# A two-layer token tower on one core: steps per unit handed out by the loads of the tower

## The chip, the cores and the metric

One core of a Trainium2 chip runs the whole kernel. The metric is the device time of one execution in microseconds (us). The engines are TensorE (PE in the profile, its weight loads PEld), VectorE (DVE), ScalarE (ACT), GpSimd (POOL) and SyncE (SP); DMA engines move data.

## The reference, cut to what matters

The input is 8 sequences of 512 tokens with 64 features. Layer 0 embeds four integer features, adds an attention over all 4096 tokens, and then a causal attention of 8 heads over blocks of 512 tokens, whose keys and values come from a product-key memory: for each token and head the 16 best of 4096 rows of a table, weighted by a softmax. Layer 1 is a gated selective scan in both directions over a sequence, and a mixture of 8 experts with the best 2.

```python
sim = jnp.einsum('pbnhd,pkhd->pbnhk', q, pk_keys)
scores, idx = jax.lax.top_k(sim, PK_TOPK)
...
final_scores, pk_idx = jax.lax.top_k(score, FINAL_TOPK)
final_scores = jax.nn.softmax(final_scores, axis=-1)
...
k = jnp.einsum('bnhk,bnhkd->bnhd', kv_scores, keys_table[ind])
v = jnp.einsum('bnhk,bnhkd->bnhd', kv_scores, values_table[ind])
...
h = h * dA + (dt_t * u_t)[..., None] * B_t[:, None, :]
y = jnp.einsum('bdn,bn->bd', h, C_t)
```

## The kernel before

A sequence is a batch b (0 to 7) of four tiles of 128 tokens. Each engine runs one long stream of instructions, in order, and the streams meet by semaphores. The order is written out by hand: every piece of work is a Python generator that gives its instructions in steps, the same steps for each engine, and `schedule` (line 374) calls them in one order for TensorE, ScalarE and VectorE.

The frame is the **unit**: one head of one tile. GpSimd gathers the 16 rows of a head (line 639, 16 indirect DMAs, three slots of rows), ScalarE multiplies each by its weight (line 1124, in four parts, `weigh`), and TensorE sums all sixteen by matmuls with the identity (line 745, `add_up`), ending the unit. Batch 0 gathers all 8 heads, 32 units. From batch 1 on only 5 heads are gathered (`GATHER`), so a batch has 20 units (`UNITS`), numbered 0 to 19 in this text.

Four lines of work are woven into the units of batch b, by a count of steps for each unit (`weave` and `batch`, lines 423 to 448):

- The **tower** (line 389) is the rest of the model: attention of tile 3 of batch b-1 (13 steps), the gates of the scan (10), direction 0 of the scan (7 steps that prepare, 18 with 16 scans of 512 columns on VectorE), attention of tile 0 of batch b, direction 1 (25 steps), the output (2), attention of tile 1, experts (12), attention of tile 2. `paced` gives each step a weight and fills the units evenly by it. By these weights the gates lie in units 2 to 4, direction 0 in units 4 to 7, attention of tile 0 in 8 and 9, direction 1 in 9 to 13, experts in 15 to 17.
- **Routing** (line 449): the choice of the 16 rows, mostly VectorE, 24 steps a tile: tile 3 of batch b+1, then a norm (3 steps) and tiles 0 to 2 of batch b+2, 99 steps a batch.
- The **rest of dense(b)** and the **start of dense(b+1)**. The three heads that are not gathered are computed over the whole table. `dense` has 16 preparing steps (`DENSE_PREP`) and 36 steps for each head, 124 in all. Preparing: 3 steps turn and split similarities, then 12 times VectorE builds a one-hot pattern (lines 1672 and 1676, two operations each, into one buffer, `one_hot`), and TensorE spreads it with 16 matmuls (line 808); the next build waits for these. Of a head's 36 steps, 32 are **chunk steps** of 128 table rows: TensorE sums (821, 829), ScalarE (1176), TensorE (831), ScalarE (1182), TensorE (839) by one step later each; the last four finish the head. In the text all 36 are called chunk steps when counted.

`DENSE_AT[b]` is the unit at which the preparing of dense(b+1) begins, and `DENSE_REST[b]` how many of the 124 steps of dense(b) are left for batch b. The preparing waits for all four tiles of route(b+1) (`dense_ready`) and for the last head of dense(b) (`v_sb`); attention of tile 0 of batch b needs those heads. A tile of route(b+2) may do four steps before the turned similarities of dense(b+1) are read (`sT_ps`), and twelve before its ranks are (`rank_ps`). The tables' chunks are loaded by SP, four buffers ahead, paced by `acc_ps`.

The counts per unit in batches 3 to 5 before: routing 4, 5, 5, 5, 5, then 3, 4, 4, 4 in the preparing units 5 to 8, then 5, 5, 6, 5, 6, 5, 6, 5, 6, 5, 6; rest of dense(b) 6, 7, 6, 7, 7; dense(b+1) 4 in each of units 5 to 8, then 6, 7, 7, 7, 7, 6, 7, 7, 7, 7, 7.

Of the kernel before, what the change touches and what calls it, by code (L numbers as in the profile page):

```python
# [16 lines left out]
B, S = 8, 512  # L17
# [41 lines left out]
UNITS0 = TPB * HEADS  # L59
UNITS = TPB * GATHER  # L60
DENSE_PREP = DENSE + TPB * DENSE + 1
HEAD_STEPS = CHUNKS + 4
DENSE_STEPS = DENSE_PREP + DENSE * HEAD_STEPS
PREP_UNITS = 4
DENSE_AT = [None, 7] + [5] * (B - 2)
DENSE_REST = [None, 56, 38] + [33] * (B - 3)


ROUTE_STEPS = 24
NORM_STEPS = 3  # L70
ROUTES_PREP = NORM_STEPS + ROUTE_STEPS // 2
WEIGH_AT = [0.0, 0.15, 0.3, 0.45]
TURN_AT = 0.2
ATTEND_STEPS = HEADS + 5
GATES_STEPS, OUT_STEPS, EXPERTS_STEPS = 10, 2, 12


DI, NST, RANK = 128, 16, 16
SOFTPLUS_STEPS = 7
# [13 lines left out]
def program(nc, A, out):  # L93
    ctx = ExitStack()
    with ctx:
# [159 lines left out]
        turn = gate[:, 2:4, :].rearrange("p a s -> p (a s)")  # L255
# [73 lines left out]
        def heads(b):  # L329

            return HEADS if opening(b) else GATHER
# [8 lines left out]
        def rows_in(b, j, hd):  # L340

            return 16 * TOPK * (unit(b, j, hd) // SLOTS + 1)

        def pairs(b):

            return (heads(b) + 1) // 2
# [27 lines left out]
        def schedule(eng, all_tokens, hand_over, sums, route_norm, route, dense, attend, gates, direction, mix_out, experts,  # L374
# [4 lines left out]
            def route_tile(t):  # L379
                yield from route(t // TPB, t % TPB)  # L380
# [8 lines left out]
            def tower(b):  # L389

                yield from attend(b - 1, TPB - 1, (ao_h, b * TPB - 1))
                yield from gates(b - 1)
                yield from direction(b - 1, 0, b * TPB)
                yield from attend(b, 0, (y_in, 2 * b - 1))
                yield from direction(b - 1, 1, b * TPB + 1)
                yield from mix_out(b - 1)
                yield from attend(b, 1, (m_done, b))
                yield from experts(b - 1)
                load_wg(b)
                yield from attend(b, 2, (y2_read, b * TPB))  # L400
# [10 lines left out]
            def evenly(steps, units):  # L411
                return [steps * (u + 1) // units - steps * u // units for u in range(units)]

            def paced(stages, units):

                weights = [w for steps, w in stages for _ in range(steps)]
                at, found = 0, [0] * units
                for w in weights:
                    found[int(at * units / sum(weights))] += 1
                    at += w  # L420
                return found

            def weave(lines, u, chores=()):

                turns = [((k + 0.5) / steps[u], i, None) for i, (_, steps) in enumerate(lines) for k in range(steps[u])]
                turns += [(at, len(lines) + k, chore) for k, (at, chore) in enumerate(chores)]
                for _, i, chore in sorted(turns, key=lambda x: x[0:2]):
                    if chore:
                        chore()
                    else:  # L430
                        next(lines[i][0])

            def batch(b, *lines):
                n = heads(b)
                for u in range(TPB * n):
                    j, hd = divmod(u, n)
                    chores = [(WEIGH_AT[q], lambda q=q: weigh(b, j, hd, q)) for q in range(len(WEIGH_AT))]
                    if u > 0 and hd % 2 == 0:
                        of = (b, j, hd // 2 - 1) if hd > 0 else (b, j - 1, pairs(b) - 1)
                        chores.append((TURN_AT, lambda: turn_kT(*of)))  # L440
                    chores.append((1.0, lambda: add_up(b, j, hd)))
                    weave(lines, u, chores)
                turn_kT(b, TPB - 1, pairs(b) - 1)

            def many(*stages):
                for stage in stages:
                    yield from stage

            def routing(b):

                yield from route(b + 1, TPB - 1)
                yield from route_norm(b + 2)
                for j in range(TPB - 1):
                    yield from route(b + 2, j)
# [13 lines left out]
            weights = []  # L468
            for i, (q, end) in enumerate(zip([2] + PARTS_BEFORE, PARTS_BEFORE)):
# [7 lines left out]
            n_routes = (TPB - 1) * ROUTE_STEPS + NORM_STEPS  # L477
            at = 20
            batch(0, (first_tower(), paced(weights, UNITS0)),
                  (first_routes, evenly(n_first, at) + [0] * (UNITS0 - at)),  # L480
                  (many(route_norm(2), *(route_tile(t) for t in range(2 * TPB, 3 * TPB - 1))),
                   [0] * at + evenly(ROUTES_PREP, PREP_UNITS) + evenly(n_routes - ROUTES_PREP, UNITS0 - at - PREP_UNITS)),
                  (dense(1, 0, DENSE_STEPS - DENSE_REST[1]),
                   [0] * at + evenly(DENSE_PREP, PREP_UNITS)
                   + evenly(DENSE_STEPS - DENSE_REST[1] - DENSE_PREP, UNITS0 - at - PREP_UNITS)))
            load_wg(0)
            turn = lambda i: (ATTEND_STEPS, 22 + 6 * i)
            halves = [(SOFTPLUS_STEPS, 20), (NST + 2, 29)]
            weights = [turn(3), (GATES_STEPS, 28), *halves, turn(0), *halves,
                       (OUT_STEPS, 20), turn(1), (EXPERTS_STEPS, 30), turn(2)]  # L490

            def dense_lines(b):
                at, n = DENSE_AT[b], DENSE_STEPS - DENSE_REST[b + 1] - DENSE_PREP
                return ((dense(b, DENSE_STEPS - DENSE_REST[b], DENSE_STEPS), evenly(DENSE_REST[b], at) + [0] * (UNITS - at)),
                        (dense(b + 1, 0, DENSE_STEPS - DENSE_REST[b + 1]),
                         [0] * at + evenly(DENSE_PREP, PREP_UNITS) + evenly(n, UNITS - at - PREP_UNITS)))

            for b in range(1, B - 2):
                at = DENSE_AT[b]
                batch(b, (tower(b), paced(weights, UNITS)),  # L500
                      (routing(b), evenly(ROUTE_STEPS, at) + evenly(ROUTES_PREP, PREP_UNITS)
                       + evenly(n_routes - ROUTES_PREP, UNITS - at - PREP_UNITS)),
                      *dense_lines(b))
                store(b - 1)

            b = B - 2
            batch(b, (tower(b), paced(weights, UNITS)),
                  (route(B - 1, TPB - 1), evenly(ROUTE_STEPS, DENSE_AT[b]) + [0] * (UNITS - DENSE_AT[b])),
                  *dense_lines(b))
            store(b - 1)  # L510

            last = attend(B - 1, TPB - 1, (ao_h, B * TPB - 1))
            batch(B - 1, (tower(B - 1), paced(weights[:-1], (TPB - 1) * GATHER) + [5, 5, ATTEND_STEPS - 10] + [0] * (GATHER - 3)),
                  (dense(B - 1, DENSE_STEPS - DENSE_REST[B - 1], DENSE_STEPS),
                   evenly(DENSE_REST[B - 1], DENSE_AT[B - 1]) + [0] * (UNITS - DENSE_AT[B - 1])),
                  (last, [0] * (TPB - 1) * GATHER + [0] * (GATHER - 2) + [2, 2]))
# [135 lines left out]
        def _(pe):  # L652
# [353 lines left out]
            def experts(b):  # L1006
# [19 lines left out]
                for j in range(TPB):  # L1026
# [4 lines left out]
                    for e in range(EXP):  # L1031
# [4 lines left out]
                yield  # L1036

            schedule(pe, all_tokens, lambda t, parity: None, (weigh, add_up, turn_kT), route_norm, route, dense, attend,
                     gates, direction, mix_out, experts, lambda b: None, lambda b: None)


        @block.scalar
        def _(act):
# [69 lines left out]
            def weigh(b, j, hd, q):  # L1113
# [3 lines left out]
                if q == 0:  # L1117
                    if hd == 0:
                        act.wait_ge(w_ready, t + 1)
                    act.wait_ge(landed[slot], rows_in(b, j, hd))  # L1120
                n = TOPK // len(WEIGH_AT)
                for k in range(n * q, n * q + n):
                    c = TOPK * hd + k
                    last = ac(rows[:, slot, k, :], rows[:, slot, k, :], ACT.Copy,  # L1124
                              scale=w_ring[:, t % RING, c:c + 1])
                if q == len(WEIGH_AT) - 1:
                    last.then_inc(weighed, 1)
# [174 lines left out]
            def experts(b):  # L1302
# [6 lines left out]
                for e in range(EXP):  # L1309
# [5 lines left out]
                    if e % 2 == 1:  # L1315
# [3 lines left out]
                yield  # L1319

            schedule(act, all_tokens, lambda t, parity: None, (weigh, add_up, turn_kT), route_norm, route, dense, attend,
                     gates, direction, mix_out, experts, load_wg, store)
            act.wait_ge(stored, 16 * B)
# [3 lines left out]
        def _(dve):  # L1327
# [495 lines left out]
            def experts(b):  # L1823
# [39 lines left out]
                for j in range(TPB):  # L1863
# [6 lines left out]
                    if j + 1 < TPB:  # L1870
# [4 lines left out]
                yield  # L1875

            schedule(dve, all_tokens, hand_over, (weigh, add_up, turn_kT), route_norm, route, dense, attend,
                     gates, direction, mix_out, experts, lambda b: None, lambda b: None)

# [46 lines left out]
```

## Time and profile before

| | us |
|---|---|
| median of 3 runs | 4867.54 (4859.14 to 4868.06) |
| profiled execution | 4863.36 |
| its span | 4861.6 |
| TensorE busy | 4049.6 (83%) |
| VectorE busy | 2883.2 (59%) |
| GpSimd busy | 2771.1 (57%) |
| ScalarE busy | 2533.7 (52%) |

The views by stage give, for each stretch of time, its length, the busy time of each engine with the number of its instructions, the granted clock of TensorE (1 is full speed), the busy share of the DMA engines and what they moved. The busy time of an engine is the union of its instructions. Engines overlap, so the shares don't add up. A unit's stretch runs here from the last matmul of line 745 of one unit to that of the next: batch 0 begins at about 226 us, batch 1 at 1023.6, and from there the batches end at 1576.9, 2112.3, 2638.1, 3170.0, 3699.6, 4197.7 and 4624.5. What follows is the last batch's scan and experts with nothing beside them.

### The profile page before, as it was taken

How to read it: one execution, taken by the hardware profiler on the slowest of the kernel's cores; microseconds unless marked ns; L12 is line 12 of the kernel's file. 1: busy time of each engine (PE TensorE's matmuls, PEld its weight loads, DVE VectorE, ACT ScalarE, POOL GpSimd, SP SyncE). 2: the span in 40 equal slices, each digit the busy share in tenths (PEclk: the TensorE clock that was granted, in tenths of full speed). 3: DMA queues.
4: the chain of work that ended last, by engine and by line, in shares of the span. 5: the costliest groups of instructions: out<-in, count | busy, mean ns of one | idle time of the engine just before them, and what ended most of it. 6: DMA issues, size and time to landing. Idle time of an engine off the chain costs nothing.

```text
span 4861.6 us, 66552 instructions
## 1 busy us (share of the span) xinstructions
PE 4049.6 (83%) x19163; PEld 2473.2 (51%) x19405; DVE 2883.2 (59%) x10548; ACT 2533.7 (52%) x6593; POOL 2771.1 (57%) x2774
## 2 busy tenths in 40 slices
PE   4698889998689959996799869996899789986756
PEld 3344455464456535564456545564556455644533
DVE  4476665347864488448864687449754852165165
ACT  1354444576456636664566536663666456655321
POOL 1277675456655656665665656565666666667600
PEclk9898899999899979998899889997999899988766
DMA  1021111122122212221222212221222122211200
GB/s 25 18 51 48 45 48 42 46 67 58 39 55 65 59 33 55 66 61 43 49 60 65 55 37 59 64 63 33 56 63 63 47 54 61 70 48 50 55 1 2
DMA packets 286888, 240.74 MB, mean 50 GB/s; under 512 B 237282, under 2 KB 237954, under 8 KB 286531
## 3 DMA queue, kind: packets, MB, share of 16 engines
q0 software_dynamic: 88064, 180.53, 14.6%
q1 hardware_dynamic: 190018, 46.55, 4.3%
q10 hardware_dynamic: 8448, 9.44, 0.6%
q8 instruction: 158, 2.59, 0.2%
q14 instruction: 200, 1.63, 0.1%
HBM read 235.25 MB, written 1.05 MB: 49 GB/s over the span
## 4 chain that ended last, share of the span: by engine, by line
PE 58%; DVE 25%; ACT 7%; DVEq 4%; issue 4%; POOL 1%; ACTq 0%; DMA 0%; POOLq 0%
PE bank L745 10%; PE bank L839 9%; PE bank L829 7%; DVE mwork L1793 4%; PE bank L711 4%; PE bank L699 4%; PE bank L882 3%; ACT rows L1124 3%; DVE mwork L1799 2%; PE bank L821 2%; PE bank L831 2%; PE bank L895 2%; DVE xzg L1747 2%; DVE mwork L1790 2%; PE bank L1032 2%
## 5 line engine op out<-in xcount | busy, mean ns | idle before, releaser
L639 POOL DMA_INDIRECT rows<-in_kv_table,ids_now x2752 | 2750.8, 1000 | 1772.7 <-issue 993.3
L1124 ACT ACTIVATE rows<-rows,w_ring 128x128 f32<-128x128 f32 x2752 | 871.9, 397 | 30.9 <-DMA rows<-in_kv_table,ids_now 28.4
L745 PEld LDWEIGHTS bank<-rows,idf 128*128 128x128 f32 x5504 | 686.1, 204 | 73.8 <-issue 68.6
L839 PE MATMUL bank<-weight,tab 128*128 128x512 f32 x1344 | 696.4, 600 | 11.3 <-ACT weight L1182 8.8
L745 PE MATMUL bank<-rows,idf 128*128 128x128 f32 x5504 | 691.3, 287 | 6.8 <-ACT rows L1124 1.8
L829 PE MATMUL bank<-part,pick 128*128 128x512 bf16 x1850 | 523.8, 387 | 54.4 <-ACT weight L1182 42.3
L1182 ACT ACTIVATE weight<-bank 128x512 f32<-128x512 f32 x672 | 398.1, 592 | 295.5 <-PE bank L831 292.8
L1176 ACT ACTIVATE away<-bank,away_from 128x512 bf16<-128x512 f32 x672 | 459.7, 684 | 5.9 <-PE bank L821 4.7
L1277 ACT ACTIVATE mwork<-dt,negA 128x512 f32<-128x512 f32 x256 | 184.5, 722 | 459.0 <-DVE mwork L1793 379.0
L1693 DVE TENSOR_REDUCE negmax<-bank 128x1 f32<-128x128 f32 (+3 forms) x256 | 122.9, 489 | 495.2 <-PE bank L883 492.4
L1131 ACT ACTIVATE k_now<-bank 128x64 f32<-128x64 f32 x172 | 38.4, 223 | 636.6 <-PE bank L745 636.6
L829 PEld LDWEIGHTS bank<-part,pick 128*128 128x128 bf16 x2016 | 191.4, 104 | 298.9 <-ACT weight L1182 122.6
L972 PE MATMUL bank<-mwork,idf 128*128 128x512 f32 x512 | 312.8, 700 | 26.1 <-DVE mwork L1799 24.6
L1793 DVE TENSOR_TENSOR_SCAN mwork<-mwork 128x512 f32<-128x512 f32 x256 | 313.6, 1225 | 24.5 <-issue 1.3
L711 PE MATMUL bank<-xzg 128*65 128x512 f32 (+2 forms) x576 | 275.2, 562 | 46.5 <-ACT xzg L1091 45.8
L839 PEld LDWEIGHTS bank<-weight,tab 128*128 128x128 f32 x1344 | 256.7, 192 | 109.1 <-ACT weight L1182 13.4
L882 PE MATMUL bank<-kT,qz 128*128 128x512 f32 (+3 forms) x512 | 207.6, 498 | 114.0 <-ACT prob L1229 80.5
L699 PE MATMUL bank<-mwork 128*128 128x512 f32 (+2 forms) x576 | 276.6, 564 | 1.1 <-issue 0.7
L821 PE MATMUL bank<-rank,pick 128*128 128x512 bf16 x650 | 251.6, 387 | 13.3 <-ACT val L1207 12.9
L1091 ACT ACTIVATE xzg<-bank 128x512 f32<-128x512 f32 (+2 forms) x288 | 157.0, 547 | 190.5 <-PE bank L699 190.1
L831 PE MATMUL bank<-away,minus_idb 128*128 128x512 bf16 x663 | 255.6, 386 | 0.2
L967 PE MATMUL bank<-bc,spread 128*128 128x512 bf16 x243 | 108.0, 445 | 164.8 <-DVE mwork L1790 160.1
(306 smaller groups left out, 6159.5 us busy)
## 6 DMA issues: line engine op xcount, KB each, us to landing
rows<-in_kv_table,ids_now POOLq DMA_INDIRECT x2752
tab<-in_kv_table SPq DMA_DIRECT2D x672, 64.0 KB
mwork<-in_W_gT ACTq DMA_DIRECT2D x8, 1024.0 KB
out<-h ACTq DMA_DIRECT2D x8, 128.0 KB, 2.3
xzg<-in_ids_by_feature SPq DMA_DIRECT2D x1, 512.0 KB, 3.7
eW<-in_L_ffn_W SPq DMA_DIRECT2D x2, 256.0 KB
wqpk<-in_L_ffn_Wq_pk SPq DMA_DIRECT2D x2, 128.0 KB
wq<-in_L_ffn_Wq SPq DMA_DIRECT2D x2, 128.0 KB
```

The source lines that it names most:

```text
L639: pool.indirect_dma_start(rows[:, slot, k, :], None, A["kv_table"], bass.IndirectOffsetOnAxis(ap=ids_now[:, parity, c:c + 1], axis=0),).th ...
L699: mm(bank[4 + j % 2][:, 0:w], fT_pad[:, P * j:P * j + P], fT_pad[:, P * lo:P * hi], start=True, stop=True).then_inc(score_ps, 1)
L711: mm(bank[7][0:D + 1, 0:w], f1[:, j, :], esc[:, j % 2, 0:w], start=(j == 0), stop=(j == TILES - 1)).then_inc(mixed, 1)
L745: last = mm(bank[0][:, 0:2 * D], idf[:], rows[:, slot_of(b, j, hd), k, :], start=(k == 0), stop=(k == TOPK - 1))
L829: mm(bank[2][:, :], pick[:, CHUNK * c:CHUNK * c + CHUNK], part[:, h, i, :], start=(i == 0), stop=False)
L831: mm(bank[2][:, :], minus_idb[:], away[:], start=False, stop=True).then_inc(L_ps, 1)
L839: mm(bank[3][:, :], tab[:, g % TABS, c % PER_TAB, :], weight[:, c % 2, :], start=(c == 0), stop=(c == CHUNKS - 1)).then_inc(acc_ps, 1)
L882: mm(ps[:, 0:P * (i + 1)], qz[:, u, :], kT[:, par, u // 2, 0:P * (i + 1)], start=True, stop=False)
L1124: last = ac(rows[:, slot, k, :], rows[:, slot, k, :], ACT.Copy, scale=w_ring[:, t % RING, c:c + 1])
L1176: ac(away[:], bank[1][:, :], ACT.Relu, bias=away_from[:, 0:1], scale=-AWAY).then_inc(away_in, 1)
L1182: ac(weight[:, c % 2, :], bank[2][:, :], ACT.Exp).then_inc(W_in, 1)
L1793: dve.tensor_tensor_scan(hst[:, way], dA[:, n % 2, way], dBu[:, way], 0.0, ALU.mult, ALU.add).then_inc(scanned, 1)
```

## The change

It changes how many steps of routing and of the dense heads stand in each unit; no instruction is added or taken away. The counts were even within a stretch. Now each tower stage carries two more numbers, its load on VectorE and on TensorE per step. `loads` adds them up per unit, and `fill` hands out steps so that tower plus steps reach one level: routing against the VectorE load at 1.65 a step, chunk steps against the TensorE load at 2.7 a step. The preparing takes 2 units in place of 4 and begins at unit 8 (in batch 7, which has none, the rest of the dense heads ends before unit 6), and `DENSE_REST` grows.

```diff
-PREP_UNITS = 4
-DENSE_AT = [None, 7] + [5] * (B - 2)
-DENSE_REST = [None, 56, 38] + [33] * (B - 3)
+PREP_FIRST, PREP_UNITS = 4, 2
+DENSE_AT = [None] + [8] * (B - 2) + [6]
+DENSE_REST = [None, 60, 52] + [48] * (B - 4) + [38]
+ROUTE_LOAD, CHUNK_LOAD = 1.65, 2.7
...
+ROUTES_FREE = NORM_STEPS + 4
...
+            def loads(stages, units, k):
+
+                steps = [(stage[1], stage[k]) for stage in stages for _ in range(stage[0])]
+                at, total, found = 0, sum(w for w, _ in steps), [0.0] * units
+                for w, load in steps:
+                    found[int(at * units / total)] += load
+                    at += w
+                return found
+
+            def fill(steps, load, each):
+
+                low, high = min(load), max(load) + steps * each
+                for _ in range(50):
+                    level = (low + high) / 2
+                    room = [max(0.0, level - x) / each for x in load]
+                    low, high = (low, level) if sum(room) > steps else (level, high)
+                done, found = 0.0, []
+                for x in room:
+                    found.append(round(done + x) - round(done))
+                    done += x
+                found[-1] += steps - sum(found)
                 return found
...
-            turn = lambda i: (ATTEND_STEPS, 22 + 6 * i)
-            halves = [(SOFTPLUS_STEPS, 20), (NST + 2, 29)]
-            weights = [turn(3), (GATES_STEPS, 28), *halves, turn(0), *halves,
-                       (OUT_STEPS, 20), turn(1), (EXPERTS_STEPS, 30), turn(2)]
+
+            turn = lambda i: (ATTEND_STEPS, 22 + 6 * i, 0.3 + 0.05 * i, 0.9 + 0.5 * i)
+            halves = lambda more: [(SOFTPLUS_STEPS, 20, 1.8, 0.4), (NST + 2, 29, 2.4 + more, 1.8)]
+            weights = [turn(3), (GATES_STEPS, 28, 1.2, 0.9), *halves(0.5), turn(0), *halves(0.0),
+                       (OUT_STEPS, 20, 0.2, 1.1), turn(1), (EXPERTS_STEPS, 30, 1.1, 2.2), turn(2)]
+            tower_dve, tower_pe = (loads(weights, UNITS, k) for k in (2, 3))
+
+            def route_fill(b):
+
+                at, to = DENSE_AT[b], DENSE_AT[b] + PREP_UNITS
+                return (fill(ROUTE_STEPS + ROUTES_FREE, tower_dve[:at], ROUTE_LOAD) + [1] * PREP_UNITS
+                        + fill(n_routes - ROUTES_FREE - PREP_UNITS, tower_dve[to:], ROUTE_LOAD))
 
             def dense_lines(b):
                 at, n = DENSE_AT[b], DENSE_STEPS - DENSE_REST[b + 1] - DENSE_PREP
-                return ((dense(b, DENSE_STEPS - DENSE_REST[b], DENSE_STEPS), evenly(DENSE_REST[b], at) + [0] * (UNITS - at)),
+                to = at + PREP_UNITS
+                return ((dense(b, DENSE_STEPS - DENSE_REST[b], DENSE_STEPS),
+                         fill(DENSE_REST[b], tower_pe[:at], CHUNK_LOAD) + [0] * (UNITS - at)),
                         (dense(b + 1, 0, DENSE_STEPS - DENSE_REST[b + 1]),
-                         [0] * at + evenly(DENSE_PREP, PREP_UNITS) + evenly(n, UNITS - at - PREP_UNITS)))
+                         [0] * at + evenly(DENSE_PREP, PREP_UNITS) + fill(n, tower_pe[to:], CHUNK_LOAD)))
```

Worked out by these functions, batches 3 to 5 get: routing 8, 9, 8, 4, 2, 0, 0, 0, 1, 1, 1, 2, 3, 7, 9, 9, 7, 8, 10, 10; rest of dense(b) 5, 5, 7, 7, 8, 6, 5, 5; dense(b+1) 8 in units 8 and 9, then 7, 6, 5, 7, 6, 6, 5, 5, 7, 6. Chunk steps (all 36 a head) per batch: batch 0 has 48 (before 52), batch 1 116 (126), batch 2 112 (113), batches 3 to 5 108 (108), batch 6 118 (108), batch 7 38 (33). In batch 6 routing is one tile, 24 steps over eight units (before over five); batch 7 has none. The tower's steps keep their units.

## Rows read from the trace of the kernel before

**Rows 1.** The page: span, busy time by engine, shares of the chain by engine.
```profile
span 4861.6 us, 66552 instructions
...
PE 4049.6 (83%) x19163; PEld 2473.2 (51%) x19405; DVE 2883.2 (59%) x10548; ACT 2533.7 (52%) x6593; POOL 2771.1 (57%) x2774
...
PE 58%; DVE 25%; ACT 7%; DVEq 4%; issue 4%; POOL 1%; ACTq 0%; DMA 0%; POOLq 0%
```

**Rows 2.** Stages (stretch, its length, busy times): batches 1, 2, 3, 6.
```profile
core 0: us, PE busy (x) PEld busy (x) DVE busy (x) ACT busy (x) POOL busy (x), PEclk, DMA share, GB/s
1023.60:1576.90 553.30, 478.06 (x2403) 291.43 (x2438) 349.54 (x1296) 320.24 (x812) 321.58 (x320) 0.93 0.23 56
1576.90:2112.30 535.40, 458.73 (x2300) 285.57 (x2335) 349.35 (x1296) 305.46 (x787) 318.05 (x317) 0.90 0.21 54
2112.30:2638.10 525.80, 448.52 (x2283) 282.03 (x2318) 349.43 (x1296) 300.27 (x779) 321.90 (x322) 0.93 0.22 55
...
3699.60:4197.70 498.10, 438.63 (x2234) 274.89 (x2268) 236.16 (x548) 293.80 (x762) 326.52 (x323) 0.93 0.23 58
```

**Rows 3.** The same view: batch 3's units 0-4, 5-7, 8-9, 10-19.
```profile
2112.30:2231.00 118.70, 112.93 (x573) 71.49 (x582) 60.99 (x281) 81.71 (x207) 80.39 (x84) 0.97 0.27 66
2231.00:2338.10 107.10, 62.27 (x317) 39.72 (x321) 97.96 (x205) 31.59 (x83) 52.52 (x49) 0.76 0.12 31
2338.10:2383.50 45.40, 34.87 (x235) 26.88 (x237) 29.55 (x148) 25.87 (x81) 30.83 (x32) 0.89 0.21 52
2383.50:2638.10 254.60, 238.45 (x1163) 143.94 (x1179) 160.92 (x665) 161.09 (x408) 158.15 (x159) 0.98 0.25 61
```

**Rows 4.** The same view: batch 3's unit 6; batch 1's units 4 to 7.
```profile
2262.40:2304.10 41.70, 26.43 (x139) 17.30 (x141) 39.12 (x61) 12.27 (x29) 17.73 (x16) 0.75 0.10 26
1130.70:1244.30 113.60, 92.27 (x359) 48.26 (x364) 93.60 (x188) 60.38 (x148) 68.19 (x64) 0.85 0.21 50
```

**Rows 5.** Costliest groups, ScalarE: a chunk step's two activations.
```profile
L1182 ACT ACTIVATE weight<-bank 128x512 f32<-128x512 f32 x672 | 398.1, 592 | 295.5 <-PE bank L831 292.8
L1176 ACT ACTIVATE away<-bank,away_from 128x512 bf16<-128x512 f32 x672 | 459.7, 684 | 5.9 <-PE bank L821 4.7
```

**Rows 6.** The chain in order of time (start, us, what), batch 3's unit 8.
```profile
2340.41 0.69 DVE weight L1672
...
2341.78 0.69 DVE weight L1676
...
2343.07 0.21 DVE negmax L1693
...
2343.82 0.49 PE bank L882 x2
...
2344.48 1.01 PE bank L808 x16
2345.51 0.69 DVE weight L1672
...
2350.36 1.72 PE bank L808 x16
2352.10 0.69 DVE weight L1672
```

**Rows 7.** Instructions in order of time: spreads of ranks in batch 0.
```profile
773.82 1.17 PE L808 MATMUL bank<-idb,weight 128*128 128x128 bf16 x16
...
778.32 1.15 PE L808 MATMUL bank<-idb,weight 128*128 128x128 bf16 x16
```

**Rows 8.** Busy time by stage: batch 7's units 0-5; batch 0's last eight.
```profile
4197.70:4351.30 153.60, 136.11 (x633) 81.08 (x645) 70.72 (x87) 94.22 (x234) 98.80 (x97) 0.92 0.22 54
791.00:1023.60 232.60, 222.29 (x916) 118.83 (x929) 104.57 (x586) 137.93 (x336) 124.17 (x128) 0.99 0.20 50
```

**Rows 9.** Line 639 alone (stretch, length, busy): units 16, 6 of batch 3.
```profile
2534.10:2567.10 33.00, 15.09 (x16) 1.00 0.20 48
2262.40:2304.10 41.70, 17.73 (x16) 0.75 0.10 26
```

More of the change, by code:

```diff
@@ L414, in paced @@
             def paced(stages, units):
-                weights = [w for steps, w in stages for _ in range(steps)]
+                weights = [stage[1] for stage in stages for _ in range(stage[0])]
                 at, found = 0, [0] * units
@@ L420, in paced @@
                     at += w
+                return found
[5 more added lines that the diff above has]
+                    at += w
+                return found
+            def fill(steps, load, each):
[9 more added lines that the diff above has]
+                found[-1] += steps - sum(found)
                 return found
@@ L481, in schedule @@
                   (many(route_norm(2), *(route_tile(t) for t in range(2 * TPB, 3 * TPB - 1))),
-                   [0] * at + evenly(ROUTES_PREP, PREP_UNITS) + evenly(n_routes - ROUTES_PREP, UNITS0 - at - PREP_UNITS)),
+                   [0] * at + evenly(ROUTES_PREP, PREP_FIRST) + evenly(n_routes - ROUTES_PREP, UNITS0 - at - PREP_FIRST)),
                   (dense(1, 0, DENSE_STEPS - DENSE_REST[1]),
-                   [0] * at + evenly(DENSE_PREP, PREP_UNITS)
-                   + evenly(DENSE_STEPS - DENSE_REST[1] - DENSE_PREP, UNITS0 - at - PREP_UNITS)))
+                   [0] * at + evenly(DENSE_PREP, PREP_FIRST)
@@ L486, in schedule @@
+                   + evenly(DENSE_STEPS - DENSE_REST[1] - DENSE_PREP, UNITS0 - at - PREP_FIRST)))
             load_wg(0)
-            turn = lambda i: (ATTEND_STEPS, 22 + 6 * i)
-            halves = [(SOFTPLUS_STEPS, 20), (NST + 2, 29)]
-            weights = [turn(3), (GATES_STEPS, 28), *halves, turn(0), *halves,
-                       (OUT_STEPS, 20), turn(1), (EXPERTS_STEPS, 30), turn(2)]
+            turn = lambda i: (ATTEND_STEPS, 22 + 6 * i, 0.3 + 0.05 * i, 0.9 + 0.5 * i)
+            halves = lambda more: [(SOFTPLUS_STEPS, 20, 1.8, 0.4), (NST + 2, 29, 2.4 + more, 1.8)]
@@ L498, in schedule @@
             for b in range(1, B - 2):
[L499 to L503, printed above, removed]
+                batch(b, (tower(b), paced(weights, UNITS)), (routing(b), route_fill(b)), *dense_lines(b))
                 store(b - 1)
```

## The prediction

> **What bounds the kernel now.** I read the page first: TensorE is busy 83% of the span, and the chain that ended last is 58% TensorE, 25% VectorE [rows 1]. Shares over the span hide which engine is late where, so I then cut the span at the last matmul of each unit (the sum of sixteen gathered rows, line 745) and read the stages. A batch from 1 to 6 is 20 units. Its steady form is batch 3: 525.8 us, TensorE busy 448.5, VectorE 349.4 [rows 2]. Inside it [rows 3] units 0 to 4 take 118.7 us with TensorE busy 112.9; units 5 to 7, where the first selective scan runs, take 107.1 with VectorE busy 98.0 and TensorE only 62.3, its granted clock 0.76; units 8 and 9 take 45.4; units 10 to 19 take 254.6 with TensorE busy 238.5. So TensorE sets the pace in fifteen units, and VectorE in five or six, worst in unit 6: 41.7 us, 39.1 of them VectorE [rows 4]. No engine is full over the batch. The loss is that both peaks stand in different units, and a batch cannot end before the sum of the later engine of each unit. TensorE's idle time, 525.8 - 448.5 = 77.3 us per batch, is all that a new order can win; it issues the same instructions.
>
> **Part 1: chunk steps move under the scan.** In batches 3 to 5 the rest of the dense heads (33 steps before unit 5) becomes 48 steps before unit 8: by the new fill 5, 5, 7, 7, 8, 6, 5, 5. Units 5 to 7 had no chunk step and get 16. The price of one: batch 1 has 18 more than batch 3 (126 against 108) and 478.06 - 448.52 = 29.5 us more of TensorE, 1.64 each; batch 2 has 5 more and 10.2 us more, 2.04 each [rows 2]. I take 1.9, as the first difference holds steps at the ends of heads, which carry little. ScalarE pays 0.68 + 0.59 us a step [rows 5], and is busy 31.6 of the 107.1 us [rows 3], so 16 steps (20 us) fit.
>
> **Part 2: what leaves units 5 to 7.** Twelve of the 16 preparing steps and 11 route steps. A preparing step of ranks is two pairs of VectorE operations, 2.66 us from the start of the first to the end of the last, then 16 small matmuls [rows 6]; nine of them and three splits stand here, about 24 + 6 us. A route step is (349.43 - 236.16)/75 = 1.5 us of VectorE, since batch 6 has 75 fewer than batch 3 [rows 2]; eleven are at most 16.6, and less here because they are the shorter ones. VectorE falls from 98.0 to 52 at the least, 65 at the most. TensorE: 62.3 less 12.4 for eight spreads of ranks, some 3 for turned similarities and 4 for route, plus 16 x 1.9 = 30.4, is 73. TensorE becomes the later engine here except in unit 6. From below, the stretch can't be under 73. From above, batch 1 already runs seven to eight chunk steps a unit beside the same scan up to unit 6: its units 4 to 7 take 113.6 us for 92.3 of TensorE [rows 4], a factor of 1.23, so 90. I take **82**: route work that stands in that row is gone here. Gain 25 us.
>
> **Part 3: preparing in two units.** Units 8 and 9 now hold all 16 preparing steps (8 a unit), two route steps in place of nine, and no chunk step in place of six. one_hot is a single buffer: VectorE builds a pair, TensorE spreads it, and only then may VectorE build the next. Beside the scan the other engine's work covered this. Now it is the path. Its pitch is bounded by rows. From below: 2.66 + 1.17 + the hand-overs is near 3.9, and where VectorE waits at once, the spreads start at 773.82 and 778.32, 4.5 us apart, with a route step between [rows 7]. From above: in unit 8 of batch 3 the builds start at 2340.41, 2345.51 and 2352.10, 5.1 and 6.6 us apart [rows 6]; there two attention steps stand between two builds, and the chain goes build, row maximum, exponential, scores, spread. With eight tower steps to eight preparing steps only one attention step stands between, and its maximum comes ahead of the build, so its chain runs under the 2.66 us. I take 4.4, near the 4.5, since the spread is at 1.0 to 1.2 us at full clock and 1.7 at half [rows 6]: 12 x 4.4 = 53, three splits at about 2.5 = 7.5, one sum of rows not hidden 3.7, the end of the attention tile (VectorE waits for its output twice) and the first scan steps 5.5: **70**. Ends: 60 at 3.9 with the small terms hidden, 90 at 6.6 with them. Loss 25 us.
>
> **Part 4: the other stretches.** Units 10 to 19 lose 9 chunk steps (69 to 60): 238.5 - 17 = 221. They take 11 route steps more, crowded at the end (9, 9, 7, 8, 10, 10 in the last six but one), and one head's end falls in unit 15, so I raise the idle time from 16 to 22: **243**, a gain of 11. Units 0 to 4 have 32 chunk steps for 33 and 31 route steps for 24, 25 of them in three units; in unit 2, where eight steps put some 12 us on VectorE beside a light TensorE, VectorE is late: **121**, a loss of 2. Batch 3 then comes to 121 + 82 + 70 + 243 = 516. No DMA is moved except through its waits; the tables' loads are issued by SP against the sums of chunks, and gathers by GpSimd against the sums of rows, both in the same order as before. No wait is added. VectorE's early route(b + 1, 3) frees the preparing from waiting for it.
>
> **The sum**, against the profiled execution (4863.4, of which the span is 4861.6). Batches 3 to 5 took 3699.6 - 2112.3 = 1587.3 [rows 2]; three times 516 gives -39. Batch 2 has 112 chunk steps for 113: 524 for 535.4, -12. Batch 1 has 116 for 126: 478 - 19 = 459 of TensorE and about 66 idle, 525 for 553.3, -28. Batch 6 has 118 for 108 (+19), little route work, so less to win at the scan, and the same dearer preparing: 513 for 498.1, +15. The last 20 units get 5 steps more, most in unit 5, where VectorE hides them; their first six units have 17 us of TensorE idle [rows 8]: -2. Batch 0's last eight units are 222.3 of 232.6 TensorE [rows 8] and lose 4 steps: -8. In all -74: 4789 for this execution. It lies 4 us under the median of the three runs, so I forecast **4795**.
>
> **Rivals.**
> - *The preparing chain takes the gain back, and more (slower).* Place: units 8 and 9. If the pitch stays at the 6.6 us of rows 6, these units take 90 for 70, six times: +120, 4915. It decides from 82 us on, a pitch of 5.4: there the 74 us are gone. For: the row stands in the same unit. Against: half the attention steps per build, and hardly a route step. Chance 0.12.
> - *The chain hides better.* Pitch 3.9, small terms covered: 60 us, -60, 4735. For: the hand-overs in rows 6 and 7 are short. Chance 0.20.
> - *The clock stays low in units 8 and 9.* TensorE's granted clock is 0.76 in units 5 to 7, where it waits for VectorE, and 0.97 before them [rows 3]; one set of spreads took 1.01 us on the chain, the one after more waiting 1.72 [rows 6]. My 4.4 lies between the two: all twelve at the slower would add 0.35 each, 4 us, and the sum of rows and the attention matmuls as much again: 8 us a batch, 4843. Beside it stands the Trainium skill, TensorE: Matmul & The Clock Gate, What's actually happening: the slow clock is the default, and activity lifts it. The trace agrees, and the rule speaks against part 3, where TensorE waits for every build, and for part 1. Chance 0.08.
> - *The scan is crowded.* TensorE runs in order, and each chunk step waits for two ScalarE results; the scan's broadcast waits behind it, and VectorE behind that. At the factor 1.23 units 5 to 7 take 90: six times 8, 4843. The fill counts 2.7 us for a chunk step where the rows give 1.9, but it fills to a level, so this shifts little. Chance 0.11.
> - *Gathers set the pace.* GpSimd issues 16 gathers a unit, 15.1 us where VectorE is quiet and 17.7 in unit 6 [rows 9], plus about 0.3 us between two: 20 to 22.7 us a unit, against a mean of 25.8 after the change. More units come near it: units 1, 2, 10 and 15. At 2 us for each of three units it is 36 in all, 4831. Beside it stands the Trainium skill, SBUF — State Buffer, Who interferes with whom: a VectorE operation in a two-port mode shuts GpSimd out while it lasts. The rows agree in direction. Chance 0.07.
>
> **How the numbers follow.** The forecast has 0.42. Faster by over 0.2% (about 10 us, what a measurement can tell from no change): nearly all of it, the well hidden chain, and most of the clock, crowded and gather cases, 0.80. Within 0.2%: what these leave, 0.07. Slower: the chain's rival with a little of the crowded case, 0.13. The range runs from the well hidden chain, 4735, to just about no change, 4868: beyond it lie the slow rival and a little at the fast end.
>
> **What would show it.** Units 5 to 7 near 82 us with TensorE's clock at 0.9 or more and VectorE not above 65 busy. Units 8 and 9 near 70, the waits of line 1672 for line 808 long, builds 4.4 us apart. Batches 2 to 5 equal to each other within some us, batch 6 longer than before. Wrong would be: units 5 to 7 above 90, builds 5.4 us apart, or waits of GpSimd's gathers gone and ScalarE waiting for landings.

## The result and the profile after

| | before | after | forecast |
|---|---|---|---|
| median, us | 4867.11 (4 runs) | 4705.59 (4 runs) | 4795 (4735 to 4868) |
| profiled execution, us | 4863.36 | 4705.28 | 4789 |

The ratio is 0.9675, with a 95% interval of 0.9659 to 0.9692: 161.5 us less, over twice the 72 us that were forecast, and below the range. The page of the changed kernel begins so (its lines stand 31 below those of before, so 745 is 776, 808 is 839, 1672 and 1676 are 1703 and 1707):

```profile
span 4703.5 us, 66794 instructions
...
PE 4042.8 (86%) x19405; PEld 2480.8 (53%) x19405; DVE 2891.6 (61%) x10548; ACT 2528.7 (54%) x6593; POOL 2795.1 (59%) x2774
...
PE 64%; DVE 20%; ACT 8%; issue 4%; DVEq 3%; POOL 2%; ACTq 0%; DMA 0%; POOLq 0%
```

TensorE's busy time is that of before within 7 us [rows 1]; what fell is the time beside it, and the chain has moved from VectorE (25% to 20%) to TensorE (58% to 64%). Both kernels have 19405 weight loads, one to a matmul; the trace of before lacks the records of 242 matmuls, which is also the whole difference in instructions between the two pages. Batches 1, 2, 3 and 6 by stage, and below them batch 3's units 0 to 4, 5 to 7, 8 and 9, and 10 to 19 (columns as in [rows 2]):

```profile
1016.90:1534.10 517.20, 472.27 (x2374) 295.61 (x2374) 349.00 (x1291) 309.01 (x795) 325.84 (x321) 0.91 0.23 59
1534.10:2041.70 507.60, 456.44 (x2347) 287.78 (x2346) 350.96 (x1297) 304.46 (x787) 323.94 (x320) 0.92 0.23 57
2041.70:2537.70 496.00, 446.16 (x2319) 283.22 (x2318) 350.57 (x1297) 299.85 (x779) 327.20 (x322) 0.92 0.24 59
3533.50:4043.70 510.20, 457.39 (x2333) 284.53 (x2332) 239.78 (x554) 303.70 (x778) 325.35 (x323) 0.93 0.23 58
2041.70:2164.10 122.40, 112.69 (x587) 70.39 (x587) 75.94 (x323) 82.67 (x211) 80.58 (x83) 0.99 0.26 62
2164.10:2227.10 63.00, 58.91 (x259) 31.65 (x257) 51.37 (x57) 40.93 (x100) 47.86 (x43) 1.00 0.23 58
2227.10:2302.40 75.30, 50.35 (x342) 43.23 (x342) 50.86 (x110) 23.11 (x75) 39.37 (x38) 0.61 0.14 35
2302.40:2537.70 235.30, 224.21 (x1135) 137.95 (x1133) 172.40 (x808) 153.14 (x394) 159.40 (x159) 0.97 0.26 64
```

Against [rows 2] and [rows 3], with the forecast of each term:

| stretch | before | forecast | after |
|---|---|---|---|
| batch 1 | 553.3 | 525 | 517.2 |
| batch 2 | 535.4 | 524 | 507.6 |
| batch 3 | 525.8 | 516 | 496.0 |
| batches 3 to 5 | 1587.3 | 1548 | 1491.8 (2041.7 to 3533.5) |
| batch 6 | 498.1 | 513 | 510.2 |
| batch 3, units 0 to 4 | 118.7 | 121 | 122.4 |
| units 5 to 7 | 107.1 | 82 | 63.0 |
| units 8 and 9 | 45.4 | 70 | 75.3 |
| units 10 to 19 | 254.6 | 243 | 235.3 |

So the shape was as foreseen, batch 6 longer and units 8 and 9 dearer, but the scan's units gave 44 us in batch 3 where 25 were expected. That one stretch holds 19 of the 20 us by which batch 3 was missed; the misses of the other three (1.4 and 5.3 us too low, 7.7 too high) nearly cancel.

One of the four executions of the kernel with idle matmuls, below, took 12056.74 us, for which no cause is known, and it is left out of the comparisons.

### The profile page after: what moved, and what is told of

Read it like the earlier page. It is cut to its first block, busy times and chain, and to the rows that moved or that the text cites. A ratio compares the mean times of both kernels' runs of the same rounds, so it can differ in the third digit from the quotient of the medians.

```text
span 4703.5 us, 66794 instructions
## 1 busy us (share of the span) xinstructions
PE 4042.8 (86%) x19405; PEld 2480.8 (53%) x19405; DVE 2891.6 (61%) x10548; ACT 2528.7 (54%) x6593; POOL 2795.1 (59%) x2774
## 4 chain that ended last, share of the span: by engine, by line
PE 64%; DVE 20%; ACT 8%; issue 4%; DVEq 3%; POOL 2%; ACTq 0%; DMA 0%; POOLq 0%
PE bank L776 12%; PE bank L870 9%; PE bank L860 7%; PE bank L742 4%; PE bank L730 4%; ACT rows L1155 3%; PE bank L1003 3%; DVE mwork L1824 3%; PE bank L839 3%; PE bank L913 3%; PE bank L862 2%; PE bank L852 2%; PE bank L926 2%; DVE weight L1707 2%; PE bank L1063 2%
## 5 line engine op out<-in xcount | busy, mean ns | idle before, releaser
L860 PE MATMUL bank<-part,pick 128*128 128x512 bf16 x2016 | 557.4, 386 | 43.9 <-ACT weight L1213 41.9
L1003 PE MATMUL bank<-mwork,idf 128*128 128x512 f32 x512 | 275.2, 621 | 20.6 <-DVE mwork L1830 20.6
L1821 DVE TENSOR_TENSOR mwork<-dtu,bank 128x512 f32<-128x512 f32 x256 | 175.3, 685 | 95.7 <-PE bank L992 90.5
```

What stands on the lines that cost most here:

```text
L860: mm(bank[2][:, :], pick[:, CHUNK * c:CHUNK * c + CHUNK], part[:, h, i, :], start=(i == 0), stop=False)
L1003: mm(bank[7][:, :], idf[:], hC[:, n % 2, :], start=(n == 0), stop=(n == NST - 1)).then_inc(y_ps, 1)
```

## The experiments

Theory A, formed from these rows: units 5 to 7 take VectorE's busy time there and some ten microseconds, whatever TensorE is given beside it. (The last words turn out too strong; see the run without chunk steps.) Theory B: it was the chunk steps, the preparing or the bounds that brought the gain, and TensorE's work is paid for in these units too. The last runs ask what units 8 and 9 are made of. All medians stand against the kernel before on the same chip (4865.6 to 4868.1 us).

### One half alone: routing, then the dense heads

```diff
-PREP_FIRST, PREP_UNITS = 4, 2
-DENSE_AT = [None] + [8] * (B - 2) + [6]
-DENSE_REST = [None, 60, 52] + [48] * (B - 4) + [38]
+PREP_FIRST, PREP_UNITS = 4, 4
+DENSE_AT = [None, 7] + [5] * (B - 2)
+DENSE_REST = [None, 56, 38] + [33] * (B - 3)
...
-                         fill(DENSE_REST[b], tower_pe[:at], CHUNK_LOAD) + [0] * (UNITS - at)),
+                         evenly(DENSE_REST[b], at) + [0] * (UNITS - at)),
...
-                         [0] * at + evenly(DENSE_PREP, PREP_UNITS) + fill(n, tower_pe[to:], CHUNK_LOAD)))
+                         [0] * at + evenly(DENSE_PREP, PREP_UNITS) + evenly(n, UNITS - at - PREP_UNITS)))
```

> The changed kernel's routing (filled against VectorE's load) with the dense heads and their preparing as in the kernel before (four preparing units from unit 5). The route steps of units 5 to 8 fall from 15 to 8 a batch. Theory A, VectorE's work in the scan units is the path: units 5 to 7 lose some 8 us in each of five batches, about 4825 us. Theory B, the gain came from the chunk steps and the preparing that moved: within 10 us of the kernel before, 4860.

Measured: 4817.93 us, ratio 0.9902 (0.9885 to 0.9918), 48 less than before. The other half:

```diff
-                return (fill(ROUTE_STEPS + ROUTES_FREE, tower_dve[:at], ROUTE_LOAD) + [1] * PREP_UNITS
-                        + fill(n_routes - ROUTES_FREE - PREP_UNITS, tower_dve[to:], ROUTE_LOAD))
+                return (evenly(ROUTE_STEPS, at) + evenly(ROUTES_PREP, PREP_UNITS)
+                        + evenly(n_routes - ROUTES_PREP, UNITS - to))
```

> The changed kernel's dense heads and preparing units, with routing spread evenly as before: 3 steps a unit before unit 8, 15 in units 8 and 9, 6 a unit after. Theory A: units 5 to 7 get 9 route steps back, some 14 us of VectorE, and take about 80 us as batch 6 of the changed kernel does; units 8 and 9 get 13 more, of which the waits for TensorE's spreads hide half, +10: about 4820 us. Theory B, routing rides along: within 20 us of the changed kernel, 4706 to 4725.

Measured: 4809.24 us, ratio 0.9885 (0.9868 to 0.9901), 57 less than before. Batch 3's units 0 to 4 and 5 to 7 with routing alone, by stage:

```profile
2094.30:2228.20 133.90, 125.64 (x602) 78.34 (x603) 73.63 (x320) 84.77 (x213) 81.21 (x85) 0.91 0.24 59
2228.20:2323.00 94.80, 60.57 (x302) 36.13 (x300) 84.44 (x152) 29.21 (x78) 52.49 (x48) 0.75 0.13 34
```

and units 5 to 7 and 8 and 9 with the dense heads alone:

```profile
2200.90:2280.70 79.80, 64.25 (x259) 34.20 (x257) 68.58 (x123) 41.66 (x102) 53.21 (x48) 0.91 0.20 52
2280.70:2359.20 78.50, 49.86 (x361) 42.74 (x360) 64.19 (x215) 25.25 (x81) 33.09 (x32) 0.70 0.11 28
```

Both totals fall near where theory A put them (4825 and 4820 expected); theory B is out for both. In units 5 to 7 length and VectorE's busy time go together: 94.8 for 84.4, 79.8 for 68.6. With routing alone the total agrees by some luck: these units gave 12.3 us where 8 were expected, and units 0 to 4, with the same chunk steps and more routing, took 133.9 us for 118.7, which no theory had. The halves give 48 and 57 us, the whole 161, so some 56 us come only with both. Units 5 to 7 hold little of that: in batch 3 the halves take 12.3 and 27.3 us from them, the whole 44.1, 4.5 more than the two. Another 8.3 stand in units 0 to 4 (+15.2 and -3.2 for the halves, +3.7 for the whole) and 5.1 in units 8 and 9 (+1.9 and +33.1, then +29.9); no run takes these apart further. Units 8 and 9 went otherwise than expected: 13.3 us more of VectorE (64.19 against 50.86) cost them 3.2, not 10; VectorE's idle time there fell from 24.4 to 14.3 us, so most of it ran where VectorE otherwise waits.

### The bounds without the fill

```diff
-                return (fill(ROUTE_STEPS + ROUTES_FREE, tower_dve[:at], ROUTE_LOAD) + [1] * PREP_UNITS
-                        + fill(n_routes - ROUTES_FREE - PREP_UNITS, tower_dve[to:], ROUTE_LOAD))
+                return (evenly(ROUTE_STEPS + ROUTES_FREE, at) + [1] * PREP_UNITS
+                        + evenly(n_routes - ROUTES_FREE - PREP_UNITS, UNITS - to))
...
-                         fill(DENSE_REST[b], tower_pe[:at], CHUNK_LOAD) + [0] * (UNITS - at)),
+                         evenly(DENSE_REST[b], at) + [0] * (UNITS - at)),
...
-                         [0] * at + evenly(DENSE_PREP, PREP_UNITS) + fill(n, tower_pe[to:], CHUNK_LOAD)))
+                         [0] * at + evenly(DENSE_PREP, PREP_UNITS) + evenly(n, UNITS - to)))
```

> The changed kernel's bounds (31 route steps before unit 8, two in units 8 and 9, 66 after; the same preparing units and rests), but steps spread evenly inside each stretch, not filled against the tower's loads. Theory A: 12 route steps come back into units 5 to 7 (+17 us of VectorE in each of five batches), and units 10 to 12 become VectorE's: about 4820 us. Theory B, only the bounds matter: 4706 to 4720.

Measured: 4793.08 us, ratio 0.9851 (0.9834 to 0.9867). Units 5 to 7 and units 10 to 19 of batch 3:

```profile
2193.00:2277.80 84.80, 70.79 (x292) 37.23 (x289) 71.55 (x116) 45.94 (x111) 50.84 (x50) 0.94 0.20 51
...
2353.40:2601.00 247.60, 230.03 (x1135) 139.41 (x1133) 174.74 (x804) 153.30 (x394) 158.03 (x158) 0.96 0.24 61
```

The fill itself is worth 87 of the 161 us. It takes 21.8 from units 5 to 7, 12.3 from units 10 to 19, and pays 12.1 in units 0 to 4 (110.3 in this run for 122.4). Theory A foresaw 4820; it was 27 too dear, as units 0 to 4 gained from the even spread, which it left out. In units 5 to 7 of this run both engines are near equally busy, VectorE 71.6 us and TensorE 70.8.

### No chunk step under the scan

```diff
-                         fill(DENSE_REST[b], tower_pe[:at], CHUNK_LOAD) + [0] * (UNITS - at)),
+                         (evenly(DENSE_REST[b], 5) + [0] * (UNITS - 5) if b < B - 1 else
+                          fill(DENSE_REST[b], tower_pe[:at], CHUNK_LOAD) + [0] * (UNITS - at))),
```

> The changed kernel, but in batches 1 to 6 the rest of the dense heads stands in units 0 to 4 (9 or 10 chunk steps each in batches 3 to 5) and none in units 5 to 7. Theory A, the scan units carry chunk steps at nearly no cost: they take their VectorE time, 51 to 56 us for 63.0, TensorE's clock falls, and units 0 to 4 pay 16 x 1.9 = 30 us more: about 20 us a batch lost in six batches, 4825 us. Theory B, chunk steps crowd the scan, each costing it about its own 1.9 us: what units 0 to 4 pay, units 5 to 7 give back, 4700 to 4730.

Measured: 4848.95 us, ratio 0.9967 (0.9954 to 0.9979). Units 0 to 4 and 5 to 7 of batch 3:

```profile
2092.00:2240.50 148.50, 139.36 (x682) 81.56 (x681) 75.36 (x323) 99.15 (x238) 81.03 (x83) 0.99 0.24 58
2240.50:2300.90 60.40, 42.20 (x164) 21.75 (x164) 51.67 (x58) 25.98 (x73) 45.49 (x42) 0.83 0.17 45
```

Sixteen chunk steps fewer shorten units 5 to 7 of batch 3 from 63.0 to 60.4; put into units 0 to 4, they lengthen those from 122.4 to 148.5, 26.1 us or 1.6 each. In batch 4 units 5 to 7 are not shorter at all, 63.4 us against 63.0:

```profile
2758.70:2822.10 63.40, 44.40 (x164) 23.93 (x163) 51.62 (x58) 25.98 (x72) 48.74 (x46) 0.78 0.17 47
```

So up to sixteen chunk steps are nearly free under the scan, and theory B is out. That placing alone is worth 143 us of the kernel's time; theory A's 120 was low, as it let units 5 to 7 give 7 to 12 us back.

They are not free without end. In the changed kernel itself `fill` gives units 5 to 7 of batch 1 21 chunk steps and those of batch 2 18, beside the same VectorE work:

```profile
1159.70:1229.80 70.10, 68.85 (x294) 36.01 (x293) 51.74 (x57) 46.51 (x111) 51.36 (x46) 1.00 0.25 61
1665.60:1731.30 65.70, 62.98 (x273) 33.35 (x271) 51.52 (x57) 43.26 (x104) 48.50 (x44) 1.00 0.24 59
```

Against batch 3 (16 steps, 63.0 us) the five more of batch 1 cost 7.1 us, 1.4 each, while VectorE's busy time stays at 51.4 to 51.7. TensorE is the later engine here: its waits in batch 3's units 5 to 7 come to 4.1 us in all, which with 58.9 busy is the whole stretch (before they came to 45).

```profile
PE bank L998 <- DVE mwork L1821: 1.8, 2, 1.6
PE bank L1003 <- DVE mwork L1830: 1.6, 1, 1.6
PE bank L860 <- ACT weight L1213: 0.7, 2, 0.5
```

The first half of theory A holds as long as VectorE is the later engine; "whatever TensorE is given" does not.

### The loads as measured

```diff
-ROUTE_LOAD, CHUNK_LOAD = 1.65, 2.7
+ROUTE_LOAD, CHUNK_LOAD = 1.5, 1.9
```

> The changed kernel with the loads of the rows, ROUTE_LOAD 1.5 for 1.65 and CHUNK_LOAD 1.9 for 2.7. Chunk steps then lean more on the units in which the tower gives TensorE little. Theory A, the fill is near its best and these numbers hardly matter: 4695 to 4715. Theory B, 2.7 was too high by 40% and costs: 10 to 30 us faster, 4675 to 4695.

Measured: 4719.70 us, ratio 0.9694 (0.9678 to 0.971), 14 us above the change's median, though the interval overlaps the change's (0.9659 to 0.9692); a little outside theory A's span and against B. Batch 3's units 5 to 7 stay at 63.0; its units 0 to 4 take 125.5 and units 10 to 19 239.5 for 235.3. The numbers act as weights against the tower's own, which were left as they are; why the change's pair does no worse is not shown.

### What units 8 and 9 are made of

A second one_hot buffer, in space shared with tiles that are idle there:

```diff
+        one_hot2 = sb("one_hot2", [P, 2 * NKEY, TOPK], BF16)
...
+        def hot_of(b, j):
+            return one_hot2 if b > 1 and j % 2 else one_hot
...
-                        last = mm(bank[3][:, P * j:P * j + P], one_hot[:, :, r], idb[:],
+                        last = mm(bank[3][:, P * j:P * j + P], hot_of(b, j)[:, :, r], idb[:],
...
-                        dve.wait_ge(rank_ps, passes(b, h) * TPB + j)
+                        dve.wait_ge(rank_ps, passes(b, h) * TPB + j - (b > 1))
...
-                        hot = one_hot[:, NKEY * side:NKEY * side + NKEY, :]
+                        hot = hot_of(b, j)[:, NKEY * side:NKEY * side + NKEY, :]
...
```

> The changed kernel with a second one_hot buffer for the dense heads of batches 2 to 7 (in space shared with away, xc_m, sq_m, shift and fval), so VectorE may build the next pattern while TensorE spreads the last. Theory A, the single buffer's hand-over is the path of units 8 and 9 (75 us in batch 3, VectorE busy 52): the builds come 3.0 to 3.3 us apart for 4.7, units 8 and 9 fall by some 18 us in each of six batches, about 4600 us. Theory B, attention's own chain holds these units: builds closer at times, but the two units within 5 us of 75, 4680 to 4706.

Measured: 4616.48 us, ratio 0.9488 (0.9472 to 0.9504), 89 less than the change alone. The chain of the changed kernel in unit 8, in order of time, has build, spread, build in turn:

```profile
2249.19 0.69 DVE weight L1703
...
2251.91 1.95 PE bank L839 x16
2253.88 0.69 DVE weight L1703
...
2256.60 1.93 PE bank L839 x16
```

With two buffers VectorE's instructions in order of time show the builds back to back, and units 8 and 9 take 59.4 us:

```profile
2224.75 1.28 DVE L1708 TENSOR_TENSOR one_hot<-key_no,didx 128x1024 bf16<-128x1024 bf16 x2
...
2227.52 1.28 DVE L1708 TENSOR_TENSOR weight<-key_no,didx 128x1024 bf16<-128x1024 bf16 x2
...
2230.29 1.28 DVE L1708 TENSOR_TENSOR one_hot<-key_no,didx 128x1024 bf16<-128x1024 bf16 x2
```

```profile
2207.30:2266.70 59.40, 41.88 (x343) 37.17 (x342) 50.03 (x110) 23.14 (x75) 39.89 (x38) 0.77 0.17 44
```

Between those builds the pitch falls from 4.69 to 2.77 us, and the two units from 75.3 to 59.4. The hand-over of the one buffer was what held them at 75; attention's chain was not.

Then TensorE's clock. Six matmuls of 512 columns, used by nothing, stand behind each spread:

```diff
                     last.then_inc(rank_ps, 1)
+                    if b > 1:
+                        for _ in range(6):
+                            mm(bank[2][:, :], pick[:, 0:P], pick[:, 0:S], start=True, stop=True)
```

> The changed kernel with six matmuls of 512 columns added behind each spread of ranks (batches 2 to 7's heads; their sums are used by nothing), so that TensorE works while VectorE builds. Theory A, the slow clock costs time in units 8 and 9 (spreads 1.93 us at 0.5, 1.20 at full): spreads at 1.2 us, builds 4.0 us apart for 4.7, some 8 us less in each of six batches, about 4660 us. Theory B, the clock falls anyhow or the added matmuls stand in the way of the attention steps: 4700 or more.

Measured: 4683.00 us, ratio 0.9621 (0.9602 to 0.964). The spreads in units 8 and 9 of batch 3, as the changed kernel's and then this kernel's group:

```profile
L839 PE MATMUL bank<-idb,weight 128*128 128x128 bf16 x192 | 21.7, 299 | 15.6 <-DVE weight L1707 15.6
```

```profile
L839 PE MATMUL bank<-idb,weight 128*128 128x128 bf16 x192 | 16.0, 243 | 10.5 <-DVE weight L1710 10.5
```

and this kernel's units 8 and 9 of batch 3 by stage (columns as in [rows 2]):

```profile
2227.40:2298.40 71.00, 53.77 (x414) 39.74 (x414) 51.55 (x111) 23.13 (x75) 39.05 (x38) 0.88 0.14 37
```

With 19 us of idle work added, the granted clock in units 8 and 9 rises from 0.61 to 0.88, the spreads fall from 21.7 to 16.0 us and the kernel by 22. So the slow clock costs time here. The 22 us are about half of what theory A (46) or my rival (48) allowed, and need not be all that it costs: the clock is not at 1.00 yet, and the added matmuls may stand in the way of other work, which no run takes apart.

With two buffers, I also gave these units more routing:

```diff
-                return (fill(ROUTE_STEPS + ROUTES_FREE, tower_dve[:at], ROUTE_LOAD) + [1] * PREP_UNITS
-                        + fill(n_routes - ROUTES_FREE - PREP_UNITS, tower_dve[to:], ROUTE_LOAD))
+                return (fill(ROUTE_STEPS + ROUTES_FREE, tower_dve[:at], ROUTE_LOAD) + [1, 7]
+                        + fill(n_routes - ROUTES_FREE - 8, tower_dve[to:], ROUTE_LOAD))
```

> The second one_hot buffer, and eight route steps in units 8 and 9 for two (1 and 7), with six less after unit 9. Theory A, VectorE still has room beside the spreads (with one buffer 13 more route steps cost units 8 and 9 only 3 us), and units 10 to 19, which wait 11 us for VectorE in all, win 3 us a batch: 4600. Theory B, with two buffers VectorE is the path of units 8 and 9, and each of six steps costs its 1.5 us there: five batches, +9 each less 3 gained, 4645.

Measured: 4649.20 us, ratio 0.9555 (0.9539 to 0.9571): 33 us worse than two buffers alone, as theory B had it. Units 8 and 9 of batch 3:

```profile
2222.90:2289.20 66.30, 44.24 (x342) 38.35 (x342) 57.68 (x187) 23.14 (x75) 39.53 (x38) 0.69 0.15 40
```

7.7 us more of VectorE cost 6.9: with two buffers VectorE's work is the path here. Units 10 to 19 stay at 235.0 with six route steps less, so TensorE holds them.

### The rule tried on batch 6

Batch 6 kept 3 route steps a unit in the change. If theory A holds, filling them must shorten its scan:

```diff
-                  (route(B - 1, TPB - 1), evenly(ROUTE_STEPS, DENSE_AT[b]) + [0] * (UNITS - DENSE_AT[b])),
+                  (route(B - 1, TPB - 1), fill(ROUTE_STEPS, tower_dve[:DENSE_AT[b]], ROUTE_LOAD) + [0] * (UNITS - DENSE_AT[b])),
```

> The kernel with two one_hot buffers, and batch 6's 24 route steps filled against the tower as in the other batches (7, 7, 7, 3, then none) for 3 a unit. Theory A, the time of units 5 to 7 is their VectorE work and some 11 us: in batch 6 they fall from 79.4 to about 63, units 0 to 4 gain at most 5: 12 to 16 us off 4616, near 4603. Theory B, units 5 to 7 are short in batches 1 to 5 for another reason than their routing: no change, 4616.

Measured: 4597.75 us, ratio 0.9443 (0.943 to 0.9456), the fastest of all: 19 us less than with two buffers alone, where 12 to 16 were expected. Batch 6's units 5 to 7 with two buffers, and then with the fill too:

```profile
3583.80:3663.20 79.40, 64.77 (x259) 33.66 (x258) 68.80 (x124) 41.73 (x103) 52.05 (x48) 0.91 0.20 52
```

```profile
3581.00:3644.30 63.30, 58.96 (x260) 31.61 (x257) 51.29 (x57) 40.92 (x100) 47.80 (x44) 1.00 0.23 59
```

79.4 to 63.3 us where 63 was expected, and units 0 to 4 took 116.3 us for 117.8, though VectorE has 17 us more there. The kernels together, for units 5 to 7:

| | chunk steps | VectorE busy | TensorE busy | length | length less the later engine's busy time |
|---|---|---|---|---|---|
| before, batch 3 | 0 | 98.0 | 62.3 | 107.1 | 9.1 |
| routing alone | 0 | 84.4 | 60.6 | 94.8 | 10.4 |
| dense heads alone | 16 | 68.6 | 64.3 | 79.8 | 11.2 |
| bounds, even | 18 | 71.6 | 70.8 | 84.8 | 13.2 |
| no chunk steps | 0 | 51.7 | 42.2 | 60.4 | 8.7 |
| after, batch 3 | 16 | 51.4 | 58.9 | 63.0 | 4.1 |
| after, batch 2 | 18 | 51.5 | 63.0 | 65.7 | 2.7 |
| after, batch 1 | 21 | 51.7 | 68.9 | 70.1 | 1.2 |

In the last three rows TensorE is the later engine, in the others VectorE (with the bounds even, hardly). The stretch follows whichever it is.

## Why the prediction was wrong

- **What bounds the kernel, and the direction**: right. The fill moves time out of the stretch where VectorE was late, and TensorE's idle time in batch 3 fell from 77.3 to 49.8 us.
- **Part 1**: the price of 1.9 us a chunk step was high; sixteen of them cost units 0 to 4 26.1 us and 26.7 of TensorE (139.4 less 112.7), 1.6 to 1.7 each.
- **Part 2 is the step that failed**: its sum for TensorE. It said that TensorE would have 73 us to do in units 5 to 7, so that they can't be under 73, and took 82 by the factor 1.23 of batch 1's row. TensorE did become the later engine, as said, but with 58.9 us of work, and waited 4.1 where the 82 left 9: 63.0. Of the 14 us by which the sum was too high some 4 are the price of the chunk steps (16 at 1.67 for 1.9). The other ten are the rest of its work, which the sum put at 42.9 us (62.3 less 12.4, 3 and 4) and which then took some 32 (58.9 less 26.7), an estimate from these rows. The 62.3 had been measured at a granted clock of 0.76, with TensorE stopping for VectorE again and again. I named that clock, wrote that it would be 0.9 or more after, and still carried the slow time over unchanged. The groups of TensorE in these units, before and after:

```profile
L972 PE MATMUL bank<-mwork,idf 128*128 128x512 f32 x32 | 22.2, 785 | 2.7 <-DVE mwork L1799 2.5
...
L967 PE MATMUL bank<-bc,spread 128*128 128x512 bf16 x15 | 7.2, 477 | 21.2 <-DVE mwork L1790 20.9 <-issue 0.2
L961 PE MATMUL bank<-bc,spread 128*128 128x512 bf16 x12 | 5.9, 489 | 5.5 <-DVE mwork L1799 5.5
```

```profile
L1003 PE MATMUL bank<-mwork,idf 128*128 128x512 f32 x32 | 16.4, 595 | 1.6 <-DVE mwork L1830 1.6
...
L998 PE MATMUL bank<-bc,spread 128*128 128x512 bf16 x16 | 6.1, 380 | 1.8 <-DVE mwork L1821 1.8
L992 PE MATMUL bank<-bc,spread 128*128 128x512 bf16 x16 | 6.1, 380 | 0.0
```

  The same 32 matmuls of the scan's sum cost 785 ns each before and 595 after, with the granted clock at 1.00; the sum over this line alone fell by 5.8 us (22.2 to 16.4). More of the matmuls also overlap: the groups of the whole stretch add up to 69.1 us before for 62.3 of busy time, and to 75.6 after for 58.9. How the ten microseconds divide between the two no run shows. The chunk steps kept TensorE at work: without them its clock here is 0.83 (batch 3) or 0.78 (batch 4), and the rest of its work alone takes 42.2 and 44.4 us. The factor 1.23 came from a row in which VectorE was busy 93.6 of 113.6 us; VectorE was the later engine there, so it says nothing on crowding. From VectorE's side my own bound, 52 to 65, with the 9 us that [rows 3] have between its busy time and the length, would have given 61 to 74, and that bound was near too, as the run without chunk steps takes 60.4 with VectorE at 51.7.
  The same error stands in the opening: 77.3 us a batch were called all that a new order can win, as if TensorE's 448.5 were fixed, while the time of the same matmuls moves with the order.
- **Part 3**: the mechanism was right, its size a little low: 75.3 for 70. The pitch is mostly 4.69 us and not 4.4: ten of batch 3's twelve spreads took 1.93 us, at a granted clock of 0.61, and two took 1.21. The second buffer shows that the hand-over is the path.
- **Part 4**: units 0 to 4 right within 2 us. Units 10 to 19 took 235.3 for 243; they were given 22 us of idle time and have 11, and TensorE is busy 224.2 for 221. The idle term was mis-sized, and I had raised it on no row; the crowded units that it named are the last six, not the last six but one.
- **The sum**: 4789 for 4705.3. Of the 84 us, 56 stand in batches 3 to 5, 16 in batch 2, 8 in batch 1, 3 in batch 6. Batch 0 became 6.7 us shorter for 8, and batch 7 4.2 for 2. Batch 1 came within 8 us partly by luck: TensorE is busy 472.3 us there for 459, and idle 44.9 for 66.
- **Rivals**: the crowded scan is out by the run without chunk steps, up to the sixteen of this change. The dear chain and the well hidden one did not come. The low clock came in units 8 and 9, and costs some 22 us by the run with idle matmuls, inside the too high sum. The gathers did not set the pace: GpSimd's busy time is 2795 us for 2771 [rows 1], the span fell by 158, and GpSimd holds 2% of the chain. The Trainium skill, TensorE: Matmul & The Clock Gate, What's actually happening, states that the slow clock is the default and that activity lifts it. The trace agrees both ways: the granted clock rose from 0.76 to 1.00 in units 5 to 7 and fell from 0.89 to 0.61 in units 8 and 9. I priced only the second; of the first the prediction says that the rule speaks for part 1, and gives it no time.

## What to carry to other kernels

Where several in-order streams are woven by hand, a stretch costs what its later engine costs, and some rest: take every movable instruction of that engine out of it first, and fill the room with work of the others until one of them is the later (here beyond some sixteen chunk steps). Before a bound is built on an engine's busy time, ask what that time will be once the engine no longer stops and its clock is another (here some 32 us for 43). A single buffer handed to and fro between two engines is hidden only as long as other work stands beside it; gather its steps in one place and it becomes the path, and then a second buffer pays (89 us here).

## What was not expected of the hardware

TensorE work can make other TensorE work cheaper. Sixteen chunk steps in units 5 to 7 raised the granted clock from 0.83 to 1.00 in batch 3 and lengthened the stretch by 2.6 us, and in batch 4 from 0.78 to 1.00 and shortened it by 0.4; and 72 idle matmuls a batch, 19 us of TensorE, shortened the kernel by 22 us.
